# Sum of step g-2's products issued ahead of turning the drive of step g+1, in TensorE's slot

## The edit

Two calls in TensorE's slot change places.

```diff
                     if g - 1 in kept:
                         spread_c(g - 1)
+                    if g >= 2:
+                        add_y(g - 2)
                     if g + 1 in turned:
                         turn(g + 1)
-                    if g >= 2:
-                        add_y(g - 2)
                     if m in (26, 27):
                         add_u(c, m - 26)
                     side_pe(eng, m, *neighbours(c))
```

## What the kernel has to compute

```python
def step(h, ins):
    dt_t, B_t, C_t, u_t = ins
    dA = jnp.exp(dt_t[..., None] * A)
    h = dA * h + (dt_t * u_t)[..., None] * B_t[:, None, :]
    y = jnp.einsum('bdn,bn->bd', h, C_t)
    return (h, y)
```

## Baseline

| what | value |
|---|---|
| three runs | 800.02, 802.36, 803.93 us |
| profiled execution | 800.52 us, span 798.7 us |
| busy, share of span | TensorE 80%, VectorE 74%, ScalarE 57%, GpSimd 53% |
| VectorE busy from 180 to 230 us | 49.80 of 50 us |
| TensorE busy from 180 to 230 us | 40.53 of 50 us, granted clock 0.97 |

### Its profile

The page is one execution under the profiler, slowest core; times in us unless marked ns, Lnnn a source line. Parts: engine busy times, 40 slices in busy tenths (PEclk is TensorE's granted clock), DMA queues, the critical chain, the costliest instruction groups (busy, mean ns, idle before and its releaser), DMA issues. The chain is left out here.

```text
span 798.7 us, 14922 instructions
## 1 busy us (share of the span) xinstructions
PE 638.1 (80%) x5300; PEld 486.6 (61%) x5300; DVE 589.2 (74%) x1532; ACT 457.3 (57%) x1119; POOL 424.7 (53%) x317
## 2 busy tenths in 40 slices
PE   7998488678787888878676866988989999898764
PEld 4333255466565665666565743877878888797553
DVE  3422689999998999989999961345667667676756
ACT  2524679978899988998677823233333333333211
POOL 0550599998999989999799740000203113030322
PEclk9999699999998999989889985555555555555555
DMA  9001233312332223322224200000000000000000
GB/s 373 28 0 46 65 120 111 102 62 76 119 113 80 79 80 113 118 80 72 86 100 127 66 0 0 2 2 2 2 2 5 2 6 5 2 5 2 5 4 8
DMA packets 21994, 45.37 MB, mean 57 GB/s; under 512 B 2464, under 2 KB 3616, under 8 KB 21536
## 3 DMA queue, kind: packets, MB, share of 16 engines
q1 hardware_dynamic: 21920, 44.42, 16.9%
HBM read 43.36 MB, written 1.05 MB: 56 GB/s over the span
## 5 line engine op out<-in xcount | busy, mean ns | idle before, releaser
L990 PE MATMUL PS<-cf,hC 128*128 128x128 f32 x1024 | 148.6, 293 | 26.8 <-POOL hC L1102 18.7
L990 PEld LDWEIGHTS PS<-cf,hC 128*128 128x128 f32 x1024 | 125.0, 151 | 62.2 <-POOL hC L1102 30.2
L1102 POOL TENSOR_TENSOR hC<-p,Crow 128x1024 f32<-128x1024 f32 x46 | 108.6, 2363 | 23.2 <-DVE p L1137 23.2
L1543 PE MATMUL PS<-hp,Wh 128*128 128x8 f16 x2540 | 93.9, 170 | 31.5 <-DVE hp L1619 29.3
L1543 PEld LDWEIGHTS PS<-hp,Wh 128*128 128x128 bf16 x2540 | 84.9, 106 | 52.2 <-DVE hp L1619 47.5
L1137 DVE TENSOR_TENSOR_SCAN p<-PS,mid 128x1024 f32<-128x1024 f32 x45 | 102.7, 2284 | 14.7 <-ACT PS L1045 11.1
L1092 POOL TENSOR_TENSOR mid<-dtu,Brow 128x1024 f32<-128x1024 f32 x45 | 106.2, 2362 | 11.0 <-DVE dtu L518 11.0
L1045 ACT ACTIVATE PS<-dt,Aneg 128x512 f32<-128x512 f32 x134 | 86.8, 681 | 28.8 <-DVE p L1137 19.3
L1578 ACT ACTIVATE gt<-PS 128x32 f32<-128x32 f32 x128 | 25.3, 197 | 128.5 <-PE PS L1543 127.0
L1137 DVE TENSOR_TENSOR_SCAN p<-mid,PS 128x1024 f32<-128x1024 f32 x41 | 93.0, 2269 | 0.6 <-ACT mid L1045 0.4
L1060 ACT ACTIVATE p<-dtuT,p 128x256 f32<-128x256 f32 x184 | 79.4, 497 | 0.0
(11 more groups left out here) (292 smaller groups left out, 1275.9 us busy)
## 6 DMA issues: line engine op xcount, KB each, us to landing
Crow<-rows_bc SPq DMA_DIRECT2D x68, 256.0 KB, 3.2
Brow<-rows_bc SPq DMA_DIRECT2D x67, 256.0 KB, 3.3
p<-pack SPq DMA_DIRECT2D x1, 4133.0 KB, 16.1
cb<-conb SPq DMA_DIRECT2D x1, 1184.0 KB, 18.5
p<-pack SPq DMA_DIRECT2D x1, 1024.0 KB, 6.9
p<-pack SPq DMA_DIRECT2D x1, 528.5 KB, 3.8
rows_bc<-dtr SPq DMA_DIRECT2D x4, 128.0 KB, 3.2
y<-res SPq DMA_DIRECT2D x8, 64.0 KB, 1.6
```

The source lines that it names most:

```text
L990: mm = eng.matmul(PS[:, YB[q], at:at + 128], hC[g % RING][:, h, (2 * q + b) * 128:(2 * q + b + 1) * 128], ident, start=(n == 0 and at == 0 ...
L1102: eng.tensor_tensor(hC[g % RING], hst[g % RING], Crow[:, j % CROWS, :].unsqueeze(1).to_broadcast([128, 2, HALF]), ALU.mult)\
L1543: mm = eng.matmul(into(g), Wh3[:, i, g * 128:(g + 1) * 128], hp[:, (t - 1) % 2, part, :], start=False, stop=True, skip_group_check=True)
```

## Measured

Slower: a run takes 2.4% more time than it did.

The kernel after takes 821.82 us (median of four runs, 818.01 to 824.57) beside 801.93 us before: a ratio of 1.0244, 95% interval 1.0196 to 1.0293. It is 19.9 us slower, twice the +10 us of the forecast, and its time lies just above the range of 804 to 821. The profiled execution took 821.38 us, its span is 819.6 us. From the page after: the busy time of the engines, and TensorE's granted clock in 40 slices.

The account below looks back on a forecast made before the run. The prediction took VectorE to bound the scan stage. It summed 8 us (late GpSimd products), 3 us (VectorE's slots) and -1 us (existing idle time) to +10 us, 812.4 us; it predicted 812 us, range 804 to 821.

Parts of the forecast that it names:

- VectorE bounds the stage, and the turned drive was always there in time: Scan stage: VectorE is the limit; in 27 scans of turned steps it idled 0.3 us in all.
- Nothing waits closely for the earlier sum: TensorE's slot: putting the sum first gains nothing, since the sum's buffer is wanted again only three steps on.
- A late product of GpSimd delays the scan of step 8 by 1.0 us: Steps where GpSimd makes product g-2: turn ends near 211.5, wanted at 210.58; two a pass, eight in all, 8 us.
- Where VectorE makes the product, sum and turn take about 2.1 us and that is a tie: Some 45 slots: sum and turn end as the next turned scan begins; at most 0.1 us lost each, 3 us.
- Some waits of ScalarE may grow: Side matmuls behind the turn keep their place, but some ScalarE waits may lengthen; no size given.
- The third of GpSimd's steps is hidden: Third GpSimd step of a pass: enough VectorE work lies between to hide the late turn, so no loss counted.
- Waits that VectorE had anyway absorb 1 us: Idle time that VectorE already has for other reasons takes up about 1 us of the loss.

## Review

### Why the prediction was wrong in size: TensorE's rate behind an undivided wait

The change cost 19.9 us (801.9 to 821.8 us). Two pieces of TensorE's work matter: the turn (L1012), which transposes the drive that VectorE scans next, and the sum (L990), which adds up the product of an earlier step, made by VectorE or GpSimd. The turn used to run while that product was being made. Now it stands behind the wait for the product and behind the sum. The wait ahead of both is in one piece, often of 2 us and more, and often TensorE is at its lower level of 1.2 GHz behind it. With an extra copy of the turn put into that wait, nothing else changed, the kernel took 811.8 us. So about 10 of the 20 us went with the half rate, and about 10 stay with the new order. This split was measured in the new order only.

The forecast was a sum of 8 us (steps where GpSimd makes the product), 3 us (steps where VectorE makes it) and -1 us (waits that VectorE had anyway). In the changed kernel the scans' waits moved by 8.4, 13.2 and -5.0 us, and by 3.6 us for ScalarE, for which the forecast had no term.

- *VectorE bounds the stage, and the turned drive was always there in time.* Right. Its scans now wait 21.6 us for the turn, where they waited for none before.
- *Nothing waits closely for the earlier sum, so nothing is gained.* Right: the span grew by 20.9 us, and every engine ran the same instructions.
- *A late product of GpSimd delays the scan of step 8 by 1.0 us; two such steps a pass, 8 us in all.* In the whole change this was met: 0.88 us at that step, and 8.4 us at these steps in all. But the delay was priced at the full rate, and it isn't even: 2.0 us at step 8 of the first pass and 3.0 us at step 16 of the last, against 0.3 to 0.9 us at the others. With the new order in those slots alone the kernel took 818.5 us, +16.7; at one of them TensorE idled 3.30 us, sum and turn ran at half rate, and the scan waited 3.75 us. With the extra turn there it was +7.9 us.
- *Where VectorE makes the product, sum and turn take about 2.1 us and that is a tie; 3 us in all, over some 45 slots.* This is the step that failed: over the 49 such slots the scans waited 13.2 us for the turn. The 2.1 us hold at 2.4 GHz only. In the last pass, behind a wait of 2.45 us, the mean clock was 0.57 of full speed, sum and turn took 3.4 us and the scan waited 1.31 us. I had read both durations where the turn still cut the wait in two. With the extra turn in the wait, these waits fell from 13.2 to 1.2 us, so at full rate the tie held nearly everywhere. With the new order in these slots alone the kernel took 815.5 us, +13.6; with the extra turn there it still took 807.7 us, +6.1, for the second reason:
- *Some waits of ScalarE may grow* was said, with no time given. They are a full term. Side matmuls behind the turn begin 0.9 us later, ScalarE's decay follows them (seen at step 15), and in the run at 807.7 us VectorE waited 20.9 us for ScalarE against 15.2 before. Making the turn wait for the product in the old order showed the same: 812.8 us, +11.0, with 23.9 us of waits for ScalarE.
- *The third of GpSimd's steps is hidden.* Right in the whole change, where no scan waited at that step. With the new order in GpSimd's slots alone, the scans lost another 2.0 us there in the last pass.
- *Waits that VectorE had anyway absorb 1 us.* They absorbed 5.0 us.

The parts don't add: at full rate 7.9 and 6.1 us alone, 9.9 us together. A VectorE made late by one waits less for the other. At step 16 of the second pass, for one, the scan waited 1.25 us for the turn with the change in GpSimd's slots alone; with both parts ScalarE already held VectorE for 1.01 us at step 15, and the wait at step 16 was 0.39 us.

That the forecast's 10 us equals the loss at full rate is luck. With the extra turn everywhere the four terms were 9.5, 1.2, 5.3 and -4.5 us, where the forecast had 8, 3, nothing and -1.

The half rate doesn't follow from the length of one wait: in the kernel after, a sum behind 2.45 us of idleness at 431.33 us ran at full speed, while the one at 424.42 us, behind the same idleness, did not. The last pass lost 12.3 us, and the waits for the turn in it are 12.4 us; with the extra turn it lost 4.2 us. Why nine of its sixteen turns were slow, and only seven of the 45 in the other passes, stays open.

### What to carry to other kernels

In an in-order engine, put what needs only an early event ahead of what needs a late one. Here the wait for the product cost nothing while it stood second; standing first it held up the turn, and the turn held up the side work behind it. When a change joins two waits of TensorE into one, price the burst behind it at 1.2 GHz as well, and see whether what hid it still does: 2.1 us beside the 2.2 us until the next scan is no margin. Then follow the work behind the moved piece to the engine that it feeds.

### What the runs showed of the hardware

More work on TensorE made the kernel faster: 61 more turns of eight transposes took it from 821.8 to 811.8 us, and the granted clock of the last pass from 0.84 to 0.98. Eight transposes of 128x128 f32, start to start of what follows, took 0.93 us at full clock and 1.76 us at half. With a late wait put ahead of two such groups in twelve slots the kernel lost 16.7 us, 1.4 us a slot, though TensorE was 79% busy over the span; with part of each wait filled it lost 7.9 us. A wait that the profile puts down to another engine can belong to the turn: three scans of the kernel after started 0.09 us after the turn's end, as all that waited for it did, under the names of ScalarE and "issue".
